# A three-stage transformer kernel: experts of two batches as one set, attention heads passed through DRAM

## The diff under test

- Experts: batches 0 and 1 of each of the feed-forward stages are one set of 16 tiles, in at most 23 tiles and 8 trips, one trip every 3 steps; so are batches 2 and 3 of the first stage. Batches 2 and 3 of the last stage stay sets of 5 trips. That is 34 trips in all, 40 before. The tokens of the next trip are loaded one step earlier; scatters and gathers are spread over steps; the first projections of the next stages are moved, and two units load their queries and keys one unit later.
- Heads: the copy out of PSUM is stored to DRAM as it is (dimension, head, query), four transfers each. At the end of a block one transfer loads the values as 128 rows (dimension and head), and another the sums of weights, each repeated on the 8 rows of its head. VectorE takes the reciprocal of 128 x 512 elements (128 x 64 before), GpSimd multiplies, and PE projects at once, with w_proj's rows in that order. Both turnings on PE and their copies are gone.
- Near bias: each piece of the shearing transfers is 16 runs on 8 rows (2 on 32 before), each of the strips' 8 runs on 64 rows (2 on 32); GpSimd composes the near bias 8 steps earlier.

```diff
+BATCHES = {(0, 0): (0, 1), (0, 2): (2, 3), (2, 0): (0, 1), (2, 2): (2,), (2, 3): (3,)}
+SETS = list(BATCHES)
+SET_OF = {(n, b): (n, first) for (n, first), batches in BATCHES.items() for b in batches}
+def trips(n, b):
+    return -(-(len(BATCHES[n, b]) * KT + E - 1) // SLOTS)
...
+    last = BATCHES[n, b][-1]
+    if (n, last, 1) in LAST:
+        return output_step(n, last, 1) + 10
+    return 8 * (WINDOWS * (n * B + last + 1) + 2) + 5
+SCATTER = {1: (13, 14, 15, 16, 17, 18, 19, 20), 2: (13, 13, 14, 15, 16, 16, 17, 17, 18, 18, 19, 19, 20, 20, 21, 21)}
+GATHER = (0, 1, 1, 2, 4, 4, 5, 5)
+def trip_step(n, b, trip):
+    return route_step(n, b) + 26 + (3 if len(BATCHES[n, b]) == 2 else 4) * trip
+def gather_step(n, b):
+    key = SET_OF[n, b]
     if (n, b, 1) in LAST:
-        return output_step(n, b, 1) + 10
-    return 8 * (WINDOWS * (n * B + b + 1) + 2) + 5
-def trip_step(n, b, trip):
-    return route_step(n, b) + 26 + 4 * trip
-def gather_step(n, b):
-    if (n, b, 1) in LAST:
-        return trip_step(n, b, TRIPS - 1) + 8
-    return route_step(n, b) + 8 * (WINDOWS + 3)
+        return trip_step(*key, trips(*key) - 1) + 8
+    if len(BATCHES[key]) == 1:
+        return route_step(*key) + 8 * (WINDOWS + 3)
+    return route_step(*key) + 52 + 32 * BATCHES[key].index(b)
...
-        return gather_step(0, b) + 8 * h + 16
-    return output_step(1, b, 1) + 8 * h + 16
+        return gather_step(0, b) + 8 * h + 18
+    return output_step(1, b, 1) + 8 * h + 72
...
-NEAR_STEPS = [8 * w + 5 for w in (WINDOWS + 3, WINDOWS + 5, WINDOWS + 7, 2 * WINDOWS + 3)]
+NEAR_STEPS = [8 * w + 5 for w in (WINDOWS + 2, WINDOWS + 4, WINDOWS + 6, 2 * WINDOWS + 2)]
...
+LATE_UNITS = [(B + b) * QUADS for n, b in SETS if n == 0]
...
+        k.heads = [[dram(f"heads{p}_{h}", [VC, H, HALF]) for h in range(2)] for p in range(2)]
...
-    heads = k.sb("heads_tokens", [P, 2, KT, H, VC])
-    heads_recip, heads_norm = k.sb("heads_recip", [P, 4, H]), k.sb("heads_norm", [P, 4, C])
+    values, sums = k.sb("values", [P, HALF]), k.sb("weight_sums", [P, HALF])
...
-        run, o, p = NEAR // 8 * NEAR_SET, piece // 4 * 2, piece % 4 * 32
-        sp.dma_start(k.cuts[quad].rearrange("p (o e) -> o p e", o=8)[o:o + 2, p:p + 32],
-                     bass.AP(k.window.tensor, (quad * WINDOW + WINDOW // 2 - MARGIN - p) * NEAR_SET + o * run,
-                             [[run, 2], [-NEAR_SET, 32], [1, run]])).then_inc(sheared[quad], 16)
+        run, p = NEAR // 16 * NEAR_SET, piece * 8
+        sp.dma_start(k.cuts[quad].rearrange("p (o e) -> o p e", o=16)[:, p:p + 8],
+                     bass.AP(k.window.tensor, (quad * WINDOW + WINDOW // 2 - MARGIN - p) * NEAR_SET,
+                             [[run, 16], [-NEAR_SET, 8], [1, run]])).then_inc(sheared[quad], 16)
...
-        j, p = piece // 4 * 2, piece % 4 * 32
-        sp.dma_start(k.strips[quad].rearrange("p j c -> j p c")[j:j + 2, p:p + 32], bass.AP(
-            k.strip_dram.tensor, (quad * 4 + j) * RELS + P + STRIP_AT - p, [[RELS, 2], [-1, 32], [1, STRIP]])
+        run, j, p = STRIP // 8, piece // 2, piece % 2 * 64
+        sp.dma_start(k.strips[quad][:, j, :].rearrange("p (o c) -> o p c", o=8)[:, p:p + 64], bass.AP(
+            k.strip_dram.tensor, (quad * 4 + j) * RELS + P + STRIP_AT - p, [[run, 8], [-1, 64], [1, run]])
...
+    def store_heads(sp, hh):
+        u, half = divmod(hh, 2)
+        block, quad = u // QUADS, u % QUADS
+        sp.wait_ge(heads_sb, hh + 1)
+        if block >= 2 and quad == 0:
+            sp.wait_ge(heads_in, ((block - 2) * 2 + half + 1) * 32)
+        for j in range(4):
+            sp.dma_start(k.heads[block % 2][half][:, quad * 4 + j, :], heads_t[32 * j:32 * j + VC, :]).then_inc(heads_out, 16)
+    def load_heads(sp, n, b, h):
+        at, block = output_index[n, b, h], n * B + b
+        sp.wait_ge(heads_out, ((block * QUADS + QUADS - 1) * 2 + h + 1) * 64)
+        if at:
+            sp.wait_ge(heads_normed, at)
+        src = k.heads[block % 2][h]
+        sp.dma_start(values[:, :], src[0:D].rearrange("d h n -> (d h) n")).then_inc(heads_in, 16)
+        sp.dma_start(sums[:, :], bass.AP(src.tensor, D * H * HALF, [[0, D], [HALF, H], [1, HALF]])).then_inc(heads_in, 16)
...
+        if step % KT == 2 and KT < step <= STEPS + 2:
+            store_heads(sp, step // KT - 1)
+        for n, b, h in OUTPUTS:
+            if step == output_step(n, b, h) - (1 if (n, b, h) in LAST else 8):
+                load_heads(sp, n, b, h)
...
+            for trip in range(count):
+                if step == trip_step(n, b, trip) + 1 and trip + 1 < count:
+                    load_tokens(sp, n, b, trip + 1)
...
     def pool_heads(pool, n, b, h):
-        at, group = output_index[n, b, h], slice(h * 4, h * 4 + 4)
-        sums = heads[:, b % 2, group, :, :]
+        at = output_index[n, b, h]
         pool.wait_ge(heads_recips, at + 1)
         if at:
-            pool.wait_ge(taken, seat[("o_turn", *OUTPUTS[at - 1])] + 1)
-        pool.tensor_tensor(heads_norm[:, :, :].rearrange("p t (h d) -> p t h d", d=D), sums[:, :, :, 0:D],
-                           heads_recip[:, :, :].unsqueeze(3).to_broadcast([P, 4, H, D]),
-                           op=ALU.mult).then_inc(heads_normed, 1)
+            pool.wait_ge(taken, seat[("o_project", *OUTPUTS[at - 1])] + 1)
+        pool.tensor_tensor(ht[:, :], values[:, :], sums[:, :], op=ALU.mult).then_inc(heads_normed, 1)
...
-            if since == (-1 if (n, b, h) in LAST else -6):
+            if since == (0 if (n, b, h) in LAST else -2):
...
+            for t, since in enumerate(SCATTER[len(BATCHES[n, b])]):
+                if step == route_step(n, b) + since:
+                    pool_scatter(pool, n, b, t)
+        for n, b in SET_OF:
+            for t, since in enumerate(GATHER):
+                if step == gather_step(n, b) + (0 if len(BATCHES[SET_OF[n, b]]) == 1 else since):
+                    pool_gather(pool, n, b, t)
...
-    def pe_heads(pe, hh):
-        bank = open_bank(pe, "heads", *divmod(hh, 2))
-        pe.wait_ge(heads_sb, hh + 1)
-        for t in range(4):
-            last = pe.transpose(bank[:, t * P:(t + 1) * P], heads_t[:, t * P:(t + 1) * P], k.ident[:, :])
-        last.then_inc(scored, 1)
...
-    def pe_output_turn(pe, n, b, h):
-        bank = open_bank(pe, "o_turn", n, b, h)
+    def pe_output_project(pe, n, b, h):
+        bank = open_bank(pe, "o_project", n, b, h)
         pe.wait_ge(heads_normed, output_index[n, b, h] + 1)
-        for t in range(4):
-            last = pe.transpose(bank[:, t * P:(t + 1) * P], heads_norm[:, t, :], k.ident[:, :])
-        last.then_inc(scored, 1)
-    def pe_output_project(pe, n, b, h):
-        bank = open_bank(pe, "o_project", n, b, h)
-        pe.wait_ge(taken, seat["o_turn", n, b, h] + 1)
...
         if hh:
-            act.wait_ge(scored, seat[("heads", *divmod(hh - 1, 2))] + 1)
+            act.wait_ge(heads_out, hh * 64)
...
-    def act_turned_heads(act, hh):
-        u, half = divmod(hh, 2)
-        block, quad = u // QUADS, u % QUADS
-        bank = take(act, "heads", u, half)
-        if block >= 2:
-            act.wait_ge(heads_normed, (block - 2) * 2 + half + 1)
-        act.activation(heads[:, block % 2, half * 4:half * 4 + 4, quad * 4:quad * 4 + 4, :],
-                       bank[:, :].rearrange("p (t j d) -> p t j d", t=4, d=32)[:, :, :, 0:VC],
-                       ACT.Copy).then_inc(taken, 1)
...
-        dve.wait_ge(taken, seat["heads", (n * B + b) * QUADS + QUADS - 1, h] + 1)
-        if at:
-            dve.wait_ge(heads_normed, at)
-        dve.reciprocal(heads_recip[:, :, :], heads[:, b % 2, h * 4:h * 4 + 4, :, D]).then_inc(heads_recips, 1)
+        dve.wait_ge(heads_in, (at + 1) * 32)
+        dve.reciprocal(sums[:, :], sums[:, :]).then_inc(heads_recips, 1)
...
-            if step == output_step(n, b, h) - (2 if (n, b, h) in LAST else 7):
+            if step == output_step(n, b, h) - (0 if (n, b, h) in LAST else 3):
...
-                        if u + 2 < UNITS:
+                        if u + 1 in LATE_UNITS:
+                            load_unit(sp, u + 1)
+                        if u + 2 < UNITS and u + 2 not in LATE_UNITS:
                             load_unit(sp, u + 2)
```

More of the change, by code:

```diff
@@ L34 @@
 E, HID = 8, 4 * C
-MT = KT + E - 1
+MT = 2 * KT + E
 BUCKETS = 32
@@ L70 @@
 SLOTS = 3
-TRIPS = MT // SLOTS
-assert TRIPS * SLOTS == MT
 OUTPUTS = [(n, b, h) for n in range(STAGES) for b in range(B) for h in range(2)]
-SETS = [(n, b) for n in (0, 2) for b in range(B)]
+BATCHES = {(0, 0): (0, 1), (0, 2): (2, 3), (2, 0): (0, 1), (2, 2): (2,), (2, 3): (3,)}
[3 more added lines that the diff above has]
+    return -(-(len(BATCHES[n, b]) * KT + E - 1) // SLOTS)
+assert all(trips(n, b) * SLOTS <= MT for n, b in SETS)
+TRIP_KEYS = [(n, b, trip) for n, b in SETS for trip in range(trips(n, b))]
 LAST = [(STAGES - 1, B - 1, h) for h in range(2)]
@@ L225, in taken_places @@
                 put("exp", u, e)
-        if step % KT == 2 and KT < step <= STEPS + 2:
```

(101 more changed lines are left out.)

127 lines of the change are left out of this document (62 added, 65 removed).

## The program it belongs to

```python
x = x + 0.5 * ffn(layernorm(x))      # stage 0
x = x + attn(layernorm(x))           # stage 1: scores + bias(rel. position), b_proj
x = x + 0.5 * ffn(layernorm(x))      # stage 2

def ffn(x):
    x = x + msa(layernorm1(x))       # softmax attention, 16 heads, then w_proj
    return x + moe(layernorm2(x))

def moe(x):                          # top-1 of 8 experts, hidden size 512
    one_hot = one_hot(argmax(x @ gate_w + gate_b), 8)
    h = gelu(einsum("td,edh->teh", x, w1))
    return einsum("te,ted->td", one_hot, einsum("teh,ehd->ted", h, w2))
```

## Baseline

| | |
|---|---|
| median of 3 runs | 2579.77 us (2579.61 to 2581.76) |
| profiled execution's own time | 2581.26 us |
| its span in the trace | 2579.4 us |
| PE busy | 2351.9 us (91%) |
| PE weight load busy | 929.4 us (36%) |
| VectorE (DVE) busy | 1960.9 us (76%) |
| ScalarE (ACT) busy | 2023.6 us (78%) |
| GpSimd (POOL) busy | 804.6 us (31%) |
| granted clock of PE, mean | 0.963 of full speed |

### Its profile

The page is one execution under the profiler, slowest core; times in us unless marked ns, Lnnn a source line. Parts: engine busy times, 40 slices in busy tenths (PEclk is TensorE's granted clock), DMA queues, the critical chain, the costliest instruction groups (busy, mean ns, idle before and its releaser), DMA issues.

```text
span 2579.4 us, 63604 instructions
## 1 busy us (share of the span) xinstructions
PE 2351.9 (91%) x24940; PEld 929.4 (36%) x24940; DVE 1960.9 (76%) x3260; ACT 2023.6 (78%) x3724; POOL 804.6 (31%) x1083
## 2 busy tenths in 40 slices
PE   4899986898999999999999999999999999999944
PEld 1232323422533543543333333332232532442534
DVE  7988884687689678668888789789999679679310
ACT  1788875787989878877777778788988988988921
POOL 1452432434253251223432311313141031232261
PEclk7899988998999999999999999999999999999977
DMA  5233245435324633633434342311212412511424
GB/s 157 82 100 107 62 145 152 131 90 140 100 64 113 180 121 121 179 106 105 122 110 132 98 127 84 95 27 27 63 27 70 111 36 61 136 36 50 126 77 124
DMA packets 259842, 257.55 MB, mean 100 GB/s; under 512 B 48876, under 2 KB 216620, under 8 KB 255416
## 3 DMA queue, kind: packets, MB, share of 16 engines
q1 hardware_dynamic: 248280, 245.10, 32.8%
q0 software_dynamic: 11264, 8.40, 1.8%
HBM read 189.54 MB, written 76.15 MB: 103 GB/s over the span
## 4 chain that ended last, share of the span: by engine, by line
PE 65%; DVE 16%; DMA 6%; issue 4%; SPq 4%; ACT 3%; POOL 1%; POOLq 0%; DVEq 0%
PE psum L976 21%; PE psum L903 12%; DVE maxes L1287 12%; PE psum L938 10%; PE psum L959 5%; PE psum L1102 5%; PE psum L1113 4%; DMA neg_max<-max_parts 3%; ACT probs L1168 3%; PE psum L919 2%; PE psum L1029 2%; SPq L500 2%; DVE biased L1292 2%; DMA q_staged<-neg_max 1%; DMA m_y<-sorted_tokens 1%
## 5 line engine op out<-in xcount | busy, mean ns | idle before, releaser
L1168 ACT ACTIVATE probs<-psum 128x512 f32<-128x512 f32 x3072 | 1658.7, 598 | 322.0 <-PE psum L938 182.9
L1287 DVE TENSOR_REDUCE maxes<-psum 128x2 f32<-128x1024 f32 x1216 | 1435.1, 1218 | 340.5 <-PE psum L903 338.0
L976 PE MATMUL psum<-probs,v_ones 128*9 128x256 f32 (+1 forms) x11520 | 942.7, 399 | 0.0
L938 PE MATMUL psum<-q_staged,k_staged 51*128 51x512 bf16 (+1 forms) x3072 | 630.0, 382 | 48.6 <-DMA q_staged<-neg_max 33.2
L903 PE MATMUL psum<-k_staged,q_staged 48*128 48x512 bf16 x3072 | 610.4, 394 | 69.9 <-DVE maxes L1287 45.2
L1292 DVE CUSTOM_DVE_ANT_0 biased<-psum,strips 128x512 bf16<-128x512 f32 x640 | 412.9, 687 | 111.5 <-PE psum L903 98.6
L689 POOL CAST max_parts<-max_turned 128x32 bf16<-128x32 f32 x96 | 20.1, 209 | 1237.1 <-DVE max_turned L1330 1237.0
L903 PEld LDWEIGHTS psum<-k_staged,q_staged 48*128 48x128 bf16 x3072 | 147.7, 93 | 705.4 <-DVE maxes L1287 368.0
L938 PEld LDWEIGHTS psum<-q_staged,k_staged 51*128 51x128 bf16 (+1 forms) x3072 | 259.2, 94 | 200.8 <-ACT probs L1168 58.9
L976 PEld LDWEIGHTS psum<-probs,v_ones 128*9 128x9 f32 x11520 | 171.0, 88 | 384.3 <-issue 281.0
L959 PE MATMUL psum<-near,ident_b 64*64 64x256 bf16 (+4 forms) x3840 | 148.7, 251 | 0.0
(11 more groups left out here) (156 smaller groups left out, 1547.1 us busy)
## 6 DMA issues: line engine op xcount, KB each, us to landing
m_w<-in_w SPq DMA_DIRECT2D x240, 256.0 KB, 3.3
near<-bias_near SPq DMA_DIRECT2D x16, 1920.0 KB, 9.9
q_staged<-q_parts SPq DMA_DIRECT2D x96, 192.0 KB
k_staged<-k_parts SPq DMA_DIRECT2D x96, 192.0 KB
strips<-bias_strips SPq DMA_DIRECT2D x16, 1152.0 KB, 5.3
q_parts<-p_part SPq DMA_DIRECT2D x23, 384.0 KB
k_parts<-p_part SPq DMA_DIRECT2D x23, 384.0 KB
bias_cuts<-bias_window SPq DMA_DIRECT2D x64, 120.0 KB
```

The lines of the kernel that those rows point to most:

```text
L938: mm_ = pe.matmul(bank[:, :], k.kst[p][rows_, j // 2, kt * P:(kt + 1) * P], k.qst[p][rows_, j // 2, half * HALF:(half + 1) * HALF], start= ...
L976: last = pe.matmul(heads_bank[32 * j:32 * j + VC, columns], k.v[:, batch_of(u) * KT + kt, u % QUADS * 4 + j, :], probs[:, step % 3 * 4 + j ...
L1168: act.activation(probs[:, step % 3 * 4 + e % 4, :], bank[:, :], ACT.Exp).then_inc(taken, 1)
L1287: dve.reduce_max(maxes[u % 2][:, half, 2 * i:2 * i + 2, t, chunk], slot, AX.X).then_inc(drained, 1)
```

## Timing with the edit

The kernel now needs 1.4% more time.

The changed kernel takes 2618.34 us (median of 6 runs, 2615.33 to 2622.36), the kernel before 2581.77 us in the same runs: 1.0141 of before, 95% interval 1.0128 to 1.0154. It is slower by 1.4%, outside the predicted 2480 to 2568 us. The profiled execution took 2628.14 us, with a span of 2626.3 us (2579.4 us before).

A forecast was written before the change was run, and what follows sets the result against it. The prediction took TensorE to bound the kernel where the change acts. Its terms gave 2580 - 106 - 10 + 55 + 7 + 5 = 2531 us; it put the likeliest time at 2525 us, 2480 to 2568 eight times in ten.

The forecast's parts named there:

- What TensorE loses: On TensorE: turning heads (62.9 us), turning back (15.3 us) and six of 40 expert trips (40.0 us) go, together 118 us.
- Counts nearly in full: Between 60 and 2460 us TensorE bounds the kernel, so nine tenths of its 118 us less work, 106 us, was counted.
- The reciprocal's stall: TensorE waits behind each of VectorE's 24 reciprocals of up to 4.4 us: 2.3 us each, 55 us more.
- Waits behind SyncE's queue: Stalls behind added transfers for heads, sums and smaller bias runs on SyncE's queue: 5 us more.
- The end of the kernel: Store and load of the last heads replace turns and copies, and the reciprocal lies bare: 7 us more.
- The experts' tokens: TensorE's 56.4 us of waiting for the experts' tokens shrinks by perhaps 10 us.
- The rival named in the prediction: Whole reciprocals cost 105 us and the maxima's later round trip through DRAM 38 us: 2624 us; chance of slower 0.09.

## Looking back

### Why the prediction was wrong

The main cause of the slowdown is the reciprocal. It is taken over 128 x 512 sums, where the kernel before took it over 128 x 64, and it holds VectorE for 3.34 us, 24 times. Cut to 64 columns, with everything else as changed, the kernel took 2541.5 us instead of 2618.3, which is 1.7% faster than before instead of 1.4% slower.

What the prediction had most wrong is that it had no term for TensorE's clock. Its terms for TensorE were 106 us less work and 57 us more waiting (55 + 7 + 5 - 10). The profiled executions have 117 us less work and 94 us more waiting, and besides 70 us for work done at the lower clock: 47 us longer instead of 49 us shorter.

- **What TensorE loses: right.** Turning the heads (62.9 + 15.3 us) and six of 40 expert trips were to take 118 us off its busy time. The experts' matmuls fell from 243.4 to 208.7 us and their turning from 23.1 to 18.7 us: 117 us with the heads.
- **"Counts nearly in full": this step failed first.** TensorE's busy time fell by 2351.9 - 2304.9 = 47 us, not 117. The other 70 us went into the same matmuls at the lower clock: TensorE was busy at half clock for 229.7 us of the trace, and for 90.4 us before, and half of the difference is 70 us. The mean granted clock fell from 0.963 to 0.930, so it stood at 1.2 GHz for 2 x (1 - 0.930) x 2626.3 = 368 us instead of 191 us. Its idle time rose by (2626.3 - 2304.9) - (2579.4 - 2351.9) = 94 us: 70 us more for VectorE's maxima, 31 us more for the maxima through DRAM, 25 us less for the experts' tokens, and smaller ones.
- **The reciprocal's stall: right mechanism, too small.** The prediction took 4.4 us for each from 8 x 545 ns; it was 3.34 us, since 543, 1744 and 3344 ns for 64, 256 and 512 columns make 6.25 ns a column and 0.14 us fixed. It let TensorE run ahead by 3 us and so counted 4.4 + 1.2 - 3 = 2.6 us of waiting, 2.3 us on average. The overlap was mis-sized: TensorE ran ahead by 0.75 to 2.9 us, 1.4 us on average, and waited 3.34 + 1.2 - 1.4 = 3.1 us. That the two estimates are near each other is luck: the reciprocal was taken too long and the overlap too long.
- **What follows the stall: no term.** Behind the waits comes a stretch at half clock: after a wait of 3.73 us the clock was 0.50 for some 5 us, and a group of value products took 1.04 us instead of 0.62. All 22 reciprocals inside the loop of steps had one, 119 us in all. The Trainium skill, "TensorE: Matmul & The Clock Gate", section "HAM oscillation — how this bites in real kernels", tells of a kernel in which every wait for a transfer throttles the engine again, so that the work behind it starts at the slow clock. The trace agrees, here with waits for VectorE. So 55 us were counted for the reciprocals, and they are worth 77 us.
- **Length matters, and so does VectorE's time.** From 1.74 to 3.34 us the 24 reciprocals cost 51 us for 38 us of VectorE, from 0.54 to 1.74 us 25 us for 29 us. Cut into eight pieces they took VectorE 101.7 us instead of 80.3, and the kernel took 2582.9 us, 36 us less. I had expected 90 us or more from that. Some 12 of the 41 us that this kernel needs more than the one with the short reciprocal lie at one place, where a piece came before its sums had landed (an estimate); the rest is left to VectorE's time, even where it is spread.
- **Waits behind SyncE's queue, 5 us: of the terms that the sum had, this one was mis-sized most.** The wait for the maxima that return through DRAM rose from 33.2 to 64.1 us, and that for late far_rows came up with 8.6 us. With the reciprocal short, the near bias put back to its old steps gave 11 us, and the second gather 8 steps later gave 11 us (each known to some 7 us). In the first, the near bias's loads and stores stand ahead of the maxima's store on SyncE; in the second, four gathers stand ahead of the maxima's parts on GpSimd. Storing heads by one transfer instead of four gave nothing that can be measured. I had looked at the head stores and not at the moved steps. The new route of the heads has a part in it all the same: by itself, on the kernel before, it raised this wait to 47.0 us.
- **The end of the kernel, 7 us: not taken apart.** The last output projection waits 7.8 us for the heads there, and 2.5 us before. No run tests this term alone.
- **The experts' tokens, 10 us: right way, undersized.** That wait fell from 56.4 to 31.9 us.
- **Heads by themselves.** The new route of the heads alone, on the kernel before, took 1.0082 of its time, 21 us more. So it loses even without the moved steps. It loses less than expected because only 10 of its 22 reciprocals inside the loop were followed by a stretch at half clock: how much a long instruction on VectorE costs depends on what stands around it.
- **The rival named in the prediction**, 2624 us by whole reciprocals and a later round trip of the maxima, is what happened in kind: 68 us of waits behind the reciprocals and 31 us more for the round trip, against the 105 and 38 us that it took. It too had no clock in it, so that its time lies within 6 us of the measured one is luck.

What stays open: with the short reciprocal 45 us are won against the kernel before (0.9829), where the saved work and token waits are 117 + 24 = 141 us. The trace of that kernel shows where most of the rest goes. TensorE's clock is 0.949 and not 0.963, which costs 25 us (139.9 us busy at half clock, 90.4 before). Its idle time is 43 us more, although the wait for tokens is 23 us less: 37 us more for the maxima through DRAM, 16 us more for VectorE (66.5 against 50.7 us), 7 us for far_rows, 9 us for GpSimd's normalised tokens, and smaller ones. Of this the two moved steps, if their gains add, account for 22 us by runs; the rest is read from the trace, and no run takes it apart. Nor was it tried what the larger expert sets are worth alone.

### What to carry to other kernels

Before work is moved to an engine with slack, look at how long one of its instructions gets, and not only at its share of the span: in this kernel a single instruction longer than what the bounding engine could run ahead stalled it, and on TensorE the stall was followed by a stretch at half clock. Ask how far the bounding engine really is ahead at that place; where it already waits for the other engine now and then, it is hardly ahead at all. Cut the instruction into pieces between the steps, which gave back 36 of 77 us here; to lay the data out so that each value is inverted once and not eight times would avoid the work, but no run tried it. When steps in a fixed order get shorter or are moved, list for each in-order queue what then stands ahead of the transfer that the bounding engine waits for.

### What the runs showed of the hardware

VectorE's reciprocal costs 6.25 ns a column and 0.14 us fixed (543, 1744 and 3344 ns at 64, 256 and 512 columns of float32), while a maximum over 1024 columns takes 1216 ns. Waits of TensorE as short as 1.6 to 3.8 us, one every 25 to 200 us, were followed by a stretch at half clock in 22 of 22 cases in the changed kernel's trace. With the heads' new route alone, ten such waits of 2.5 to 3.8 us were followed by one, and five of 1.2 to 2.0 us were not. So a short wait does not always bring it.
